# Waits for the data in place of three meetings of all engines, and a logits tile moved between other matrix products

**Trace summary.** The page is one execution under the profiler, slowest core; times in us unless marked ns, Lnnn a source line. Parts: engine busy times, 40 slices in busy tenths (PEclk is TensorE's granted clock), DMA queues, the critical chain, the costliest instruction groups (busy, mean ns, idle before and its releaser), DMA issues.

```text
span 1782.4 us, 30388 instructions; the slowest of 8 cores (1770.1 to 1782.4 us)
## 1 busy us (share of the span) xinstructions
PE 1582.5 (89%) x9900; PEld 789.2 (44%) x9900; DVE 1384.3 (78%) x2038; ACT 1093.3 (61%) x1628; POOL 119.3 (7%) x163
## 2 busy tenths in 40 slices
PE   4887786899977878998739999999999999999998
PEld 2454553444444553444314444444444444444443
DVE  6765557788857887886988889889899898998960
ACT  4764465778741233445767687777777777767751
POOL 2110000000000000000000110101101111011011
PEclk9999989999999999999969999999999999999999
DMA  9925753985236644666800380652907618166063
GB/s 202 198 80 144 204 174 125 217 223 175 90 118 145 141 168 148 201 201 125 102 17 1 63 109 2 105 68 42 113 18 101 72 29 117 27 91 81 11 84 48
DMA packets 61754, 195.25 MB, mean 110 GB/s; under 512 B 6656, under 2 KB 9120, under 8 KB 56224
## 3 DMA queue, kind: packets, MB, share of 16 engines
q0 software_dynamic: 27024, 69.21, 29.9%
q1 hardware_dynamic: 34576, 124.10, 22.6%
HBM read 168.11 MB, written 77.61 MB: 138 GB/s over the span
## 4 chain that ended last, share of the span: by engine, by line
PE 57%; DVE 19%; issue 11%; DMA 6%; ACT 5%; DVEq 1%; ACTq 0%; SPq 0%; POOL 0%; POOLq 0%
PE pp L934 18%; PE pp L893 17%; PE pp L733 4%; PE pp L791 4%; PE pp L817 3%; PE pp L544 3%; DVE rs L1393 2%; DVE rs L1431 2%; DMA xq_sp<-rs 2%; DVE rs L1387 2%; DMA wr<-Wv 1%; DVE rs L1409 1%; DMA wr<-w1T 1%; DMA rs<-x 1%; DVE rs L1357 1%
## 5 line engine op out<-in xcount | busy, mean ns | idle before, releaser
L893 PE MATMUL pp<-rs,wr 128*128 128x512 bf16 x2048 | 484.7, 381 | 22.5 <-DVE rs L1475 11.3
L934 PE MATMUL pp<-wr,ag 128*128 128x512 fp8e4 x2048 | 477.8, 379 | 0.0
L893 PEld LDWEIGHTS pp<-rs,wr 128*128 128x128 fp8e4 x2048 | 198.8, 98 | 261.6 <-issue 29.9
L934 PEld LDWEIGHTS pp<-wr,ag 128*128 128x128 bf16 x2048 | 200.6, 98 | 242.9 <-issue 5.1
L1785 ACT ACTIVATE rs<-rs,cb_sb,cw_sb 128x512 f32<-128x512 f32 x256 | 194.6, 807 | 92.5 <-DVE rs L1409 92.4
L1409 DVE TENSOR_TENSOR rs<-pp,rs 128x1024 f32<-128x1024 f32 x128 | 156.6, 1223 | 81.7 <-PE pp L893 77.6
L1747 ACT ACTIVATE hx<-rs 128x512 f32<-128x512 f32 x256 | 159.2, 628 | 52.7 <-DVE rs L1393 49.4
L1393 DVE SCALAR_TENSOR_TENSOR rs<-rs,cw_sb 128x512 f32<-128x512 f32 x256 | 180.1, 745 | 0.0
L1387 DVE SCALAR_TENSOR_TENSOR rs<-rs,cw_sb 128x512 f32<-128x512 f32 x256 | 179.8, 743 | 0.0
L1718 ACT CAST ag<-rs 128x1024 bf16<-128x1024 int16 x128 | 132.9, 1047 | 71.2 <-DVE rs L1475 62.1
L1475 DVE TENSOR_TENSOR rs<-hx,pp 128x1024 int16<-128x1024 f32 x128 | 145.5, 1215 | 10.6 <-PE pp L928 10.6
(11 more groups left out here) (163 smaller groups left out, 1723.3 us busy)
## 6 DMA issues: line engine op xcount, KB each, us to landing
wr<-w1T SPq DMA_DIRECT2D x32, 1024.0 KB, 6.2
wr<-w2T SPq DMA_DIRECT2D x32, 1024.0 KB, 6.8
rs<-x SPq DMA_DIRECT2D x32, 512.0 KB, 10.5
out<-rs SPq DMA_DIRECT2D x32, 512.0 KB, 2.7
out<-x POOLq DMA_DIRECT2D x8, 2048.0 KB, 26.7
out<-bo POOLq DMA_DIRECT2D x8, 2048.0 KB, 27.4
out<-rs POOLq DMA_DIRECT2D x64, 256.0 KB, 7.8
xq_sp<-rs SPq DMA_DIRECT2D x32, 256.0 KB, 4.5
```

The costliest lines, as they stand in the source:

```text
L893: ins = pe.matmul(pb[4 + 2 * (g % 2) + j], self.w1f[:, kc * DH + hc * 128: kc * DH + hc * 128 + 128], xq[:, kc], start=(kc == 0), stop=(kc ...
L934: return pe.matmul(self.pb[bank], self.h2q[:, hc * TT + tb * 128:hc * TT + tb * 128 + 128], self.w2f[:, hc * D + half * 512: hc * D + half ...
```

**Starting point.**

| what | value |
|---|---|
| time, median of 3 runs | 1786.68 us (1785.37 to 1791.34) |
| time of the profiled execution | 1784.05 us |
| span of its slowest core (core 3) | 1782.4 us (cores 1770.1 to 1782.4) |
| busy: TensorE / VectorE / ScalarE / GpSimd | 89% / 78% / 61% / 7% |
| chain that ended last: PE / DVE / issue / DMA / ACT | 57% / 19% / 11% / 6% / 5% |
| mean granted TensorE clock, slowest core | 0.969 |

**Task.**

```python
xn = _layernorm(x, axis=-1)
...
s1 = softmax(einsum('bhld,bhmd->bhlm', q, k_l))     # the "first" softmax
s2 = softmax(einsum('bhmd,bhnd->bhmn', q_l, k_l))
s3 = softmax(einsum('bhmd,bhld->bhml', q_l, k))     # the "third" softmax
z_star = moore_penrose_pinv(s2, ITERS)
out = s1 @ (z_star @ (s3 @ v))
attn = out.transpose(0, 2, 1, 3).reshape(B, L, A) @ Wo + bo
...
h = bit_linear(xn, w1)
h = silu(depthwise_conv1d(h, conv_w, conv_b))
ffn = bit_linear(h, w2)
return x + attn + ffn
```

**Modification.** Three of the five meetings go: those ahead of the first softmax of either sequence, and the one ahead of the feed-forward part. The meeting between the sequences stays. In their place SyncE waits for all eight output-weight products before it loads x of the second sequence, and for the last small product (`zt_ps`) before it loads the feed-forward input; TensorE waits for the last attention evictions (`at_ev`) before the feed-forward products; ScalarE waits for the attention stores (`at_st`) one step later than it did, and for a store of `inv` ahead of the first softmax. The output-weight products use other PSUM pairs (1, 3, 2 in place of 0, 1, 3), which leaves pair 0 free, and the two halves of the first logits tile are put behind the third and the sixth product. The first softmax's own loop then begins with tile 1.

```diff
--- before.py
+++ after.py
@@ -305,8 +305,8 @@
                 self.sp_inv(sp, 0)
         sp.wait_ge(S["blk"], 16)
         sp.wait_ge(S["inv_st"], 16)
-        self.barrier(sp, "sp")
-
+
+        sp.wait_ge(S["g_ps"], NPAIR)
         self.sp_ln(sp, 1, 0)
         self.sp_ln(sp, 1, 1)
         for i in range(NB + LAG):
@@ -329,8 +329,9 @@
                 self.sp_inv(sp, 1)
         sp.wait_ge(S["blk"], 32)
         sp.wait_ge(S["inv_st"], 32)
-        self.barrier(sp, "sp")
-
+
+
+        sp.wait_ge(S["zt_ps"], 2)
         for i in range(2):
             sp.wait_ge(S["xq_st%d" % i], 16 * NB)
         sp.wait_ge(S["inv_st"], 32)
@@ -487,9 +487,9 @@
         for s in range(NSEQ):
             self.pe_landmarks(pe, s)
             self.pe_third(pe, s)
-            self.barrier(pe, "pe")
             self.pe_first(pe, s)
-            self.barrier(pe, "pe")
+            if s == 0:
+                self.barrier(pe, "pe")
         self.pe_ffn(pe)
 
     def pe_xl(self, pe, b):
@@ -767,8 +767,10 @@
         pe.wait_ge(S["w_o"], 16 * (s + 1))
         pe.wait_ge(S["p3_cp"], 4 * NPAIR * (s + 1))
         for pr in range(NPAIR):
-            if pr == 2:
+            if pr == 1:
                 pe.wait_ge(S["a1_ev1"], NPAIR * (s + 1))
+            elif pr == 2:
+                pe.wait_ge(S["a1_ev0"], NPAIR * (s + 1))
             elif pr >= 3:
                 pe.wait_ge(S["g_ev%d" % ((pr - 3) % 2)], 4 * s + (pr - 3) // 2 + 1)
             for h in range(2):
@@ -778,9 +780,11 @@
                                              pr * D + h * 512 + 512],
                                 start=True, stop=True)
             ins.then_inc(S["g_ps"], 1)
+            if pr in (2, 5):
+                self.pe_logits1(pe, s, 0, pr // 3)
 
     def g_bank(self, pr):
-        return self.pp[(0, 1, 3)[pr % 3]]
+        return self.pp[(1, 3, 2)[pr % 3]]
 
     def pe_logits1(self, pe, s, i, h):
         S = self.S
@@ -798,6 +802,9 @@
         S = self.S
         g = s * NB + i
         pe.wait_ge(S["l_sm"], g + 1)
+        if i == 0:
+            pe.wait_ge(S["g_ev0"], 4 * (s + 1))
+            pe.wait_ge(S["g_ev1"], 4 * (s + 1))
         if g:
             pe.wait_ge(S["l_cp"], g)
         for j in range(KC):
@@ -822,7 +829,7 @@
 
     def pe_first(self, pe, s):
         if s:
-            for i in range(NB + 1):
+            for i in range(1, NB + 1):
                 if i < NB:
                     self.pe_logits1(pe, s, i, 0)
                 if i:
@@ -836,7 +843,7 @@
             ln = 2 <= i < NB + 2
             if ln:
                 self.pe_ln_x(pe, 1, i - 2)
-            if i < NB:
+            if 1 <= i < NB:
                 self.pe_logits1(pe, s, i, 0)
                 self.pe_logits1(pe, s, i, 1)
             if i >= LAG:
@@ -878,6 +885,7 @@
         S = self.S
         pb = self.pb
         pe.wait_ge(S["wt_dv"], 4 * NPC)
+        pe.wait_ge(S["at_ev"], 2 * NSEQ * NB)
         xq = self.xq.rearrange("p (tb kc c) -> p kc tb c", tb=NTB, kc=KC)
         for gt in range(NG):
             pe.wait_ge(S["xq_ld"], 16 * (gt + 1))
@@ -999,9 +1007,9 @@
         for s in range(NSEQ):
             self.dve_landmarks(ve, s)
             self.dve_third(ve, s)
-            self.barrier(ve, "dve")
             self.dve_first(ve, s)
-            self.barrier(ve, "dve")
+            if s == 0:
+                self.barrier(ve, "dve")
         self.dve_ffn(ve)
 
     def dve_stats(self, ve, s, b):
@@ -1495,9 +1503,10 @@
         for s in range(NSEQ):
             self.act_landmarks(ac, s)
             self.act_third(ac, s)
-            self.barrier(ac, "act")
+            ac.wait_ge(S["inv_st"], 16 * (s + 1))
             self.act_first(ac, s)
-            self.barrier(ac, "act")
+            if s == 0:
+                self.barrier(ac, "act")
         self.act_ffn(ac)
 
     def act_z(self, ac, s, b):
@@ -1698,13 +1707,14 @@
 
     def act_ffn(self, ac):
         S = self.S
-        for i in range(2):
-            ac.wait_ge(S["at_st%d" % i], 16 * NB)
         for gt in range(NG):
             self.act_centre(ac, gt, 0)
             for p in range(NHP):
                 if gt and p == A_TO // 2 - 1:
                     self.act_out(ac, gt - 1, 0, (2, 3))
+                if gt == 0 and p == 0:
+                    for i in range(2):
+                        ac.wait_ge(S["at_st%d" % i], 16 * NB)
                 if p + 1 < NHP:
                     self.act_centre(ac, gt, p + 1)
                 if gt and p == A_TO // 2 - 2:
@@ -1808,7 +1818,6 @@
             self.gp_weight(gp, "WqT", self.slot[1], "w_qt")
             gp.wait_ge(S["l3_nm"], s * NPAIR + 4)
             self.gp_weight(gp, "Wo", self.slot[0], "w_o")
-            self.barrier(gp, "gp")
             if s == 0:
                 for i in range(NB + LAG):
                     self.gp_ln(gp, 1, i)
@@ -1816,7 +1825,7 @@
                         self.gp_weight(gp, "Wq", self.slot[0], "w_q")
                     if i == 6:
                         self.gp_weight(gp, "Wk", self.slot[1], "w_k")
-            self.barrier(gp, "gp")
+                self.barrier(gp, "gp")
         for i in range(2):
             gp.wait_ge(S["at_st%d" % i], 16 * NB)
         self.gp_add_x(gp, 0)
```

**Outcome.** Run time stayed within half a per cent, down by 0.29%.

The kernel after takes 1780.41 us (median of 12 runs), the kernel before 1785.07 us in 12 runs on the same chip. The ratio is 0.9971, with a 95% interval of 0.9961 to 0.9982: about 5.2 us less, between 3.2 and 7.0 us. Timed once more, the ratio was 0.9959 (0.9932 to 0.9986).

A forecast was written before the change was run, and what follows sets the result against it. Each removed meeting was priced at its own seam, with the vector engine pacing the stages behind the second-sequence and feed-forward seams. Terms 1.0 - 0.9 - 2.1 - 0.3 = -2.3 us gave 1784.4 us, range 1779.5 to 1788.0.

The forecast's parts named there:

- Feed-forward part, waiting: Start of feed-forward: TensorE, released by SyncE after its two loads, now goes on right after the last eviction; gain 2.1 us.
- Feed-forward part, clock: First feed-forward products, at about half their later rate: a shorter pause may keep the clock up, some 1.5 us, counted 0.3.
- Second sequence's seam: Second sequence's first softmax: second half's maximum no longer waits for TensorE, so the sum comes about 0.9 us sooner.
- the maximum of the first half starts about when it did: Second sequence's first softmax: first half's maximum still starts behind the last eviction, at about its old time; no size given.
- First sequence's seam: First sequence's first softmax: load of x waits for the last output-weight product, delayed by the logits halves; cost 1.0 us.
- waits for a load: First sequence's seam: the vector engine waits for a load of x, issued at 286.19 us and used at 291.54.

**Why the prediction was right in direction and too small.**

The forecast was 1784.4 us, 2.3 us less than 1786.68, from four terms. The measured time is 1780.41 us, 0.9971 of before (0.9961 to 0.9982), about 5.2 us less. The time lies in the range that was given (1779.5 to 1788.0), by 0.9 us, but the gain is twice what was summed. Of the 4.0 us between forecast and measured time 1.6 come from the kernel before, which took 1785.07 us when both were run together. That the change stayed within 0.3%, by the forecast the likeliest outcome (0.74), is close to luck: it was 0.29%, and 0.41% when timed once more. The main cause of the measured outcome is the meeting ahead of the feed-forward part: with that meeting alone taken away the kernel took 0.998 of its time before (0.9967 to 0.9994), and the stretch from the last attention eviction to the first scaling became 3.17 us shorter on the mean of the cores, as it did in the whole change (3.16 us).

- *Feed-forward part, waiting: 2.1 us forecast.* Right: the first products now start 0.25 us behind the last eviction, where it was 2.23 us, a gain of 1.98 us. The reason given, that TensorE was held by SyncE's two loads, is right for most of it: with only these loads issued behind the meeting the stretch fell to 0.99 us. The other 0.74 us are the meeting itself.
- *Feed-forward part, clock: 0.3 us forecast, as a small chance of 1.5 us.* This term was mis-sized. The first products ran at a granted clock of 0.50 on 6 of 8 cores before and on none after; products to first scaling fell from 5.10 to 3.92 us, a gain of 1.18 us. With TensorE idle for 0.93 to 1.69 us ahead of these products the clock was not low there on any core, 56 of 56 in seven profiles. The forecast priced the whole of it about rightly at 1.5 us (5.51 against 3.92 us on a slow core), but gave it one chance in five. Still, the length of the pause alone does not decide: with the meeting put back in the kernel after, and TensorE idle for 3.0 us, 1 core of 8 was slow, where before, idle for 2.9 us, it was 6. Nor has the fall only moved ahead of the stretch that is measured here: 7 of 8 cores before had an earlier fall as well, under or just ahead of the last attention product, and from the start of that product to its last eviction it took 6.28 us before and 5.84 and 6.05 us after.
- *Second sequence's seam: 0.9 us forecast, since the second half's maximum no longer waits for TensorE.* The gain was 1.42 us (12.39 to 10.97 us from the first product to the first sum). The forecast step happened: the second half's maximum now starts 0.96 us behind the first half's, where it was 1.73 us, a gain of 0.77 us. The step that failed is "the maximum of the first half starts about when it did": it starts 7.83 us after the first product, where it was 8.49 us, which gives the other 0.66 us. Before, the logits waited for the meeting, and with it for the evictions of all products. The moved tile was not needed for the gain: with the tile back behind the products the second half's maximum waited for TensorE again, yet the first half's started after 6.94 us and the sum came after 10.84 us. With the meeting away but the old PSUM pairs, the sum came after 11.82 us, since the logits still waited for pair 0; the new pairs, which the forecast did not price, gave the other 0.98 us.
- *First sequence's seam: a cost of 1.0 us forecast.* The mechanism, that the moved logits tile delays the load of x, was there; the size was not. The load of x left 0.76 us later against the first product on the slowest core, and VectorE then waited for it on all 8 cores (0.86 to 2.48 us), where before one core waited there, for 0.61 us. Yet the first sum moved from 12.70 us to 12.90 in one run of the kernel after and to 12.40 in another: on the slowest core the maxima before had ended 11.1 us after the first product (290.93, counted from 279.81), which is when x is ready now (292.21, counted from 281.12). The row that was read as "waits for a load" was a wait of 0.61 us on one core; nearly all of the 5.26 us from the load's issue to its landing were covered by the maxima. And what remains is not carried on: with the tile back in the loop the first sum came after 11.3 to 11.5 us, yet the program's span, on the mean of all cores and runs, was the same (1772.2 us, and 1772.7 with the tile moved).
- *The sum.* Measured at the seams it is +0.20 - 1.42 - 1.98 - 1.18 = -4.4 us, against the forecast 1.0 - 0.9 - 2.1 - 0.3 = -2.3. Read over longer stretches, the whole gain lies behind the second sequence's first output-weight product: from there to the end the program took 1111.5 us before and 1106.3 us after. Of these 5.2 us, 3.6 lie between the start of the last attention product and the first scaling (13.62 to 10.01 us), 1.4 at the second sequence's seam, and the two stretches that the change does not touch make +0.3 and -0.4 us. What stands ahead of that product took between 664.9 and 672.6 us in the nine profiles, so a part of a microsecond in the first sequence cannot be told there.

Taken by times alone, the last meeting (0.998) and all the rest of the change (0.9982, with 0.9969 to 0.9996, measured with the last meeting put back) look alike, and only the seams separate them. With the meeting put back, mean spans fell by 3.9 us from the kernel before; 1.42 us of that lie at the second sequence's seam and 0.8 us are the clock, which was low at the feed-forward start on 1 core of 8 instead of 6. In its profile another 0.5 us lie between the start of the last attention product and the last eviction (6.28 to 5.77 us), and 1.3 us behind the first scaling (962.1 to 960.8 us), in a part that is the same program in both; why it was shorter there stays open.

**What to carry to other kernels.**

Price a meeting of all engines by what its last arrival still has to do and by what the held engine could have done: here 1.24 us were two transfers that nobody behind the meeting needed yet, and in another place the meeting and a shared PSUM pair made TensorE wait for evictions. Waits for the data and banks of its own for the next stage gave the gain; moving work between other products gave nothing. When a difference is a few microseconds in 1,800, compare the same stretch between the same two instructions on all cores, since the times alone cannot separate causes of this size.

**What the runs showed of the hardware.**

The clock of TensorE at the first feed-forward products fell to 0.50 (1.2 GHz) on 7 of 16 cores in the two profiles in which TensorE had stood idle there for 2.87 to 3.01 us, and on none of 56 cores in the seven profiles in which it had for 0.93 to 1.69 us. In the kernel after every core had a fall earlier, under or just ahead of the last attention product (core 3, windows of 2 us):

```profile
806.00:808.00 2.00, 1.65 (x4) 0.58 (x5) 0.00 (x0) 0.10 (x1) 0.00 (x0) 0.50 0.00 0
808.00:810.00 2.00, 2.00 (x8) 0.83 (x7) 0.00 (x0) 0.33 (x1) 0.00 (x0) 0.73 0.00 0
810.00:812.00 2.00, 1.30 (x7) 0.39 (x4) 0.00 (x0) 0.84 (x2) 0.00 (x0) 1.00 0.00 0
```

In the kernel before 7 of 8 cores had such a fall too, and 5 of these 7 fell a second time at the feed-forward products. Core 3 was the eighth: there alone the fall moved from the feed-forward products to the last attention product, which took 4.96 us after the change and 3.61 us before it (timelines of core 3, after and before):

```profile
806.35 4.96 PE L824 MATMUL pp<-ag,rs 128*128 128x512 bf16 x16 [1.41 <-ACT rs L1668]
...
808.90 3.61 PE L817 MATMUL pp<-ag,rs 128*128 128x512 bf16 x16 [1.41 <-ACT rs L1659]
```

The Trainium skill, on the page "TensorE: Matmul & The Clock Gate", in its part on the clock gate, says that the monitor behind this clock runs free and does not start with the kernel, so that the point of a change differs from run to run. The traces agree as far as they go: with the last meeting put back, cores with the same program and nearly the same idle time of TensorE, 3.0 us, differed (1.89 against 3.57 us for eight matmuls). Whether that is the reason was not tried.
